# A transformer layer with linear attention: the branch moved beside the projections, three fill products in other PSUM banks, weight rounding spread over three engines, y's transposes moved ahead

## The diff under test

- Fill, step 1: `kv2`, `kv3` and `qT` of sequence 1 are written to three `fps` banks, with semaphores of their own, so that the projections wait for no `ring` bank. The sum of the low bits is made ahead of `apply_rest(1)`. The branch stands right behind `project_q(1)` and one `keep_busy` matmul of 512 columns in float32; `project_out(1)`, the feature sums and the rest sums of sequence 1 move behind it.
- The low-bit checks are cut anew: VectorE makes three of the five, ScalarE two. VectorE rounds 4 of the 11 chunks of 512 weight columns, GpSimd 5, ScalarE 2, and the waits for them stand ahead of the layer that reads them. VectorE's `sum_squares(2)` moves behind `norm_scale`, and one `phi_k_main` ahead of it.
- Every step with a tail: y's four transposes go to `ring` bank 2, right behind those of the state, ahead of the third tile of layer 1, where they were behind `apply_rest`, in `fps` bank 0. VectorE's add of x1 and y (`sum_z`) moves from behind `normalise` to between the second gate product and the first `gate_lo`; the variance (`var_of_z`) stays where it was.

The helpers left out only pick the bank and semaphore of `kv2`, `kv3` and `qT` in step 1 for their readers.

```diff
@@ -42,18 +42,19 @@
 RING = (
-    ("stateT", MIDDLE, 0), ("restT", MIDDLE, 1), ("xT", FRONT, 2), ("acc0", MIDDLE, 0), ("acc1", MIDDLE, 1),
+    ("stateT", MIDDLE, 0), ("restT", MIDDLE, 1), ("xT", FRONT, 2), ("yT", TAIL, 2), ("acc0", MIDDLE, 0), ("acc1", MIDDLE, 1),
     ("kv0", FRONT, 3), ("kv1", FRONT, 2), ("kv2", FRONT, 3), ("kv3", FRONT, 2), ("qT", FRONT, 0), ("out", MIDDLE, 1),
...
     ("a0", FFN, 0), ("b0", FFN, 1), ("a1", FFN, 2), ("b1", FFN, 3), ("a2", FFN, 0), ("b2", FFN, 1), ("a3", FFN, 2),
-    ("b3", FFN, 3), ("yT", TAIL, 0), ("two0", FFN, 1), ("two1", FFN, 2), ("two2", FFN, 3), ("two3", FFN, 0),
+    ("b3", FFN, 3), ("two0", FFN, 1), ("two1", FFN, 2), ("two2", FFN, 3), ("two3", FFN, 0),
     ("three0", FFN, 1), ("three1", FFN, 3), ("three2", FFN, 2), ("x1T", MIDDLE, 0), ("three3", FFN, 1), ("y", FFN, 3))
 FIRST_ONLY = {"xT": 2}
+ELSEWHERE = {(1, "kv2"), (1, "kv3"), (1, "qT")}
...
@@ -130,9 +132,8 @@
-        middle_of_rest = oh1 + 3 * N + 5 * N // 2
-        CHECKS = ((0, o3, 0), (o3, oh1, 1), (oh1, oh1 + 3 * N, 2), (oh1 + 3 * N, middle_of_rest, 3),
-                  (middle_of_rest, WN, 3))
+        to_act = oh1 + 5 * N // 2
+        CHECKS = ((0, o3, 0), (o3, oh1, 1), (oh1, to_act, 2), (to_act, oh2, 2), (oh2, WN, 3))
         w_hi = sb("w_hi", [P, WN], F32R)
...
@@ -266,13 +268,27 @@
-        def round_weights(eng, ops, part):
-            a, b = w_parts[part]
+        FRONT_BANK = {"kv2": 1, "kv3": 2, "qT": 3}
+        def front_bank(t, what):
+            return fps[:, FRONT_BANK[what], :] if is_step(t, 1) and what in FRONT_BANK else ring[:, bank_of(RING, what), :]
+        def wait_kv(eng, t, j):
+            if is_step(t, 1) and j >= 2:
+                eng.wait_ge(front_free, j - 1)
+            else:
+                eng.wait_ge(ring_free[bank_of(RING, f"kv{j}")], read(RING, t, f"kv{j}"))
+        W_CHUNKS = [(b - a) // N for a, b in w_parts]
+        def weight_chunks(eng, part, chunks):
             eng.wait_ge(ffn_w_loaded[part], 16 * LOADS[part])
-            for c in range(a, b, N):
-                op = ops.tensor_copy(w_hi[:, c:c + N], w_raw[:, c:c + N])
-            op.then_inc(w_hi_ready[part], 1)
+            for n in chunks:
+                c = w_parts[part][0] + n * N
+                yield w_hi[:, c:c + N], w_raw[:, c:c + N]
@@ -386,23 +402,27 @@
                         pe.wait_ge(qkv_w_ready, 7)
-                bank_wait(RING, ring_free, t, f"kv{j}")
+                if not (is_step(t, 1) and j >= 2):
+                    bank_wait(RING, ring_free, t, f"kv{j}")
                 for n, (x_part, w_part) in enumerate(((xnT_hi, w_qkv_hi), (xnT_hi, w_qkv_lo), (xnT_lo, w_qkv_hi))):
-                    mm = nc.tensor.matmul(ring[:, bank_of(RING, f"kv{j}"), 0:KV], x_part[:, j * P:(j + 1) * P],
+                    mm = nc.tensor.matmul(front_bank(t, f"kv{j}")[:, 0:KV], x_part[:, j * P:(j + 1) * P],
                                           w_part[:, 0:KV], start=(n == 0), stop=(n == 2))
-                mm.then_inc(ring_full, 1)
+                mm.then_inc(front_full if is_step(t, 1) and j >= 2 else ring_full, 1)
             def project_q(t):
-                bank_wait(RING, ring_free, t, "qT")
+                if not is_step(t, 1):
+                    bank_wait(RING, ring_free, t, "qT")
                 for n, (x_part, w_part) in enumerate(((xnT_hi, w_qkv_hi), (xnT_hi, w_qkv_lo), (xnT_lo, w_qkv_hi))):
-                    mm = nc.tensor.matmul(ring[:, bank_of(RING, "qT"), :], w_part[:, KV:], x_part[:, :],
+                    mm = nc.tensor.matmul(front_bank(t, "qT"), w_part[:, KV:], x_part[:, :],
                                           start=(n == 0), stop=(n == 2))
-                mm.then_inc(ring_full, 1)
+                mm.then_inc(front_full if is_step(t, 1) else ring_full, 1)
...
                     pe.wait_ge(q_lo_ready, t + 1)
+                elif is_step(t, 1):
+                    pe.wait_ge(q_front_ready, 1)
                 else:
@@ -543,11 +563,11 @@
                 pe.wait_ge(f_free[bank_of(FPS, "y")], read(FPS, t - 1, "y"))
-                bank_wait(FPS, f_free, t, "yT")
+                bank_wait(RING, ring_free, t, "yT")
                 for j in range(NT):
-                    mm = nc.tensor.transpose(fps[:, bank_of(FPS, "yT"), j * P:(j + 1) * P], yT[:, j * P:(j + 1) * P],
+                    mm = nc.tensor.transpose(ring[:, bank_of(RING, "yT"), j * P:(j + 1) * P], yT[:, j * P:(j + 1) * P],
                                              ident)
-                mm.then_inc(f_full, 1)
+                mm.then_inc(ring_full, 1)
@@ -583,11 +603,20 @@
                     if is_step(t, 2):
-                        for part in range(4):
-                            pe.wait_ge(w_hi_ready[part], 1)
+                        pe.wait_ge(w_out_loaded, 16)
+                        project_out(1)
+                        sums_of_q(1, 0)
+                        sums_of_q(1, 1)
+                        rest_of_q(1, 0)
+                        for f in (2, 3, 4):
+                            sums_of_q(1, f)
+                        rest_of_q(1, 1)
+                        pe.wait_ge(front_free, 2)
                         transpose_x1(1, 0)
...
                         keep_busy(256, 3)
+                    if is_step(t, 2):
+                        pe.wait_ge(w_hi_ready[0], W_CHUNKS[0])
                     if ffn:
@@ -599,6 +628,10 @@
                         transpose_rest(t)
+                    if is_step(t, B + 2):
+                        last_transposes()
+                    elif tail:
+                        transpose_y(t)
                     if is_step(t, 0):
@@ -607,13 +640,11 @@
                         apply_rest(t)
-                    if is_step(t, B + 2):
-                        last_transposes()
-                    elif tail:
-                        transpose_y(t)
                     if front:
...
                         project_kv(t, 1)
+                    if is_step(t, 2):
+                        pe.wait_ge(w_hi_ready[2], W_CHUNKS[2])
                     if ffn:
@@ -636,6 +667,9 @@
                         sums_of_q(t, 0)
+                    if is_step(t, 2):
+                        pe.wait_ge(w_hi_ready[1], W_CHUNKS[1])
+                        pe.wait_ge(w_hi_ready[3], W_CHUNKS[3])
                     if ffn:
@@ -684,9 +718,8 @@
-            def keep_busy(columns, bank=0):
-                ones = v_one[:, :, :, :].rearrange("p j h e -> p (j h e)")
+            def keep_busy(columns, bank=0, ones=v_one[:, :, :, :].rearrange("p j h e -> p (j h e)")):
                 nc.tensor.matmul(fps[:, bank, 0:columns], ones[:, 0:P], ones[:, 0:columns], start=True, stop=True)
@@ -699,27 +732,19 @@
                 apply_main(1)
+                pe.wait_ge(lo_sums_ready, 2)
+                pe.wait_ge(first_lo_ready, 3)
+                nc.tensor.matmul(fps[0:1, 0, 0:len(CHECKS)], half_c, lo_sums[:, :], start=True, stop=True)\
+                    .then_inc(lo_sums_added, 1)
                 apply_rest(1)
...
                 project_q(1)
-                pe.wait_ge(lo_sums_ready, len(CHECKS) - 1)
-                pe.wait_ge(first_lo_ready, 1)
-                nc.tensor.matmul(fps[0:1, 3, 0:len(CHECKS)], half_c, lo_sums[:, :], start=True, stop=True)\
-                    .then_inc(lo_sums_added, 1)
-                keep_busy(256)
-                pe.wait_ge(w_out_loaded, 16)
-                project_out(1)
-                sums_of_q(1, 0)
-                sums_of_q(1, 1)
-                rest_of_q(1, 0)
-                for f in (2, 3, 4):
-                    sums_of_q(1, f)
-                rest_of_q(1, 1)
...
             pe.wait_ge(lo_sum_ready, 1)
+            keep_busy(N, 0, sel_raw)
             lo_bits = pe.value_load(lo_sum[:, :].bitcast(mybir.dt.int32))
...
@@ -872,8 +909,7 @@
                 if is_step(t, 1):
-                    weights_low_bits(3)
-                    weights_low_bits(4)
+                    weights_low_bits(2)
                 if ffn:
@@ -886,6 +922,8 @@
                     load_table(ACT.Gelu)
+                if is_step(t, 1):
+                    copy_q(t)
                 if front:
@@ -897,7 +935,7 @@
                     gelu(t, 0, 1)
-                if front and not is_step(t, 0):
+                if front and not is_step(t, 0) and not is_step(t, 1):
                     copy_q(t)
@@ -931,12 +969,13 @@
                 if is_step(t, 1):
+                    round_weights(1, range(1))
+                    round_weights(3, range(3, 4))
                     x1_hi(t)
...
                     weights_low_bits(1)
-                    weights_low_bits(2)
                 if front and not is_step(t, 0) and not is_step(t, 1):
...
@@ -1036,14 +1076,17 @@
             def sum_z(t, par):
-                bank = bank_of(FPS, "yT")
+                bank = bank_of(RING, "yT")
                 if is_positive(t - 3):
                     dve.wait_ge(out_ready, t - 3)
-                dve.wait_ge(f_full, written(FPS, t, "yT"))
```

(89 more changed lines are left out.)

## The program it belongs to

```python
def attn(x, gamma, w_q, w_kv, w_out):
    # 8 heads of 16; rms_norm(x) = gamma * x / |x| * 128 ** 0.5
    q, k, v = heads(rms_norm(x) @ w_q), *heads(rms_norm(x) @ w_kv)
    q = taylor(q * 16 ** -0.5)          # [1, x, x (x) x * 0.5 ** 0.5]
    k = taylor(k)
    kv_state = einsum('bhnd,bhne->bhde', k, v)
    den = einsum('bhnd,bhd->bhn', q, k.sum(axis=2))
    out = einsum('bhnd,bhde->bhne', q, kv_state) / maximum(den, 1e-5)[..., None]
    return merge_heads(out) @ w_out

def ffn(x):
    h = silu(x @ w1.T * s1) * (x @ w2.T * s2)
    h = gelu(h @ h1.T * hs1)
    h = gelu(h @ h2.T * hs2)
    return h @ w3.T * s3

x = layernorm(x + attn(x))
return layernorm(x + ffn(x))
```

## Where the time went without the edit

| | before |
|---|---|
| median of 3 runs (range) | 560.39 us (559.06 to 560.48) |
| profiled execution: time, span | 558.12 us, 556.1 us |
| TensorE matmul busy | 536.8 us (97%) |
| TensorE weight load busy (overlaps) | 405.2 us (73%) |
| VectorE busy | 452.8 us (81%) |
| ScalarE busy | 457.5 us (82%) |
| GpSimd busy | 198.7 us (36%) |
| mean granted TensorE clock | 0.992 |
| chain that ended last | PE 90%, issue 1%, DVE 1%, ACT 1%, POOL 1% |

### One profiled run, no edit

The page is one execution under the profiler, slowest core; times in us unless marked ns, Lnnn a source line. Parts: engine busy times, 40 slices in busy tenths (PEclk is TensorE's granted clock), DMA queues, the critical chain, the costliest instruction groups (busy, mean ns, idle before and its releaser), DMA issues.

```text
span 556.1 us, 11605 instructions
## 1 busy us (share of the span) xinstructions
PE 536.8 (97%) x3580; PEld 405.2 (73%) x3580; DVE 452.8 (81%) x971; ACT 457.5 (82%) x943; POOL 198.7 (36%) x275
## 2 busy tenths in 40 slices
PE   7869999999999999999999999999999999999995
PEld 4445887768687786868777686877868687786774
DVE  5767869979797897978799797978889787988674
ACT  3966898888879888888979888797988889797774
POOL 3653434244343514435341443534144353310001
PEclk9988999999999999999999999999999999999999
DMA  8202100221111011111101111110111210010001
GB/s 273 80 22 58 57 2 21 40 58 39 58 31 44 19 38 57 38 57 38 39 18 38 57 38 57 35 43 16 44 51 38 57 38 19 1 33 6 4 18 38
DMA packets 28405, 23.81 MB, mean 43 GB/s; under 512 B 3552, under 2 KB 21472, under 8 KB 28384
## 3 DMA queue, kind: packets, MB, share of 16 engines
q1 hardware_dynamic: 28096, 23.43, 15.4%
q10 hardware_dynamic: 288, 0.10, 0.1%
HBM read 19.31 MB, written 4.22 MB: 42 GB/s over the span
## 4 chain that ended last, share of the span: by engine, by line
PE 90%; issue 1%; DVE 1%; ACT 1%; POOL 1%; POOLq 0%; DVEq 0%
PE fps L503 29%; PE fps L506 29%; PE ring L439 6%; PE ring L469 5%; PE ring L417 5%; PE ring L391 4%; PE ring L478 3%; PE ring L486 2%; PE ring L398 2%; PE fps L548 1%; PE fps L494 1%; PE ring L426 1%; PE ring L449 1%; DVE h L1071 1%; PE ring L456 0%
## 5 line engine op out<-in xcount | busy, mean ns | idle before, releaser
L503 PE MATMUL fps<-hid_hi,w_hi 128*128 128x512 f32 (+1 forms) x584 | 230.6, 396 | 0.0
L506 PE MATMUL fps<-hid_lo,w_hi 128*128 128x512 f32 (+1 forms) x584 | 227.3, 390 | 0.9 <-DVE hid_lo L1085 0.5
L503 PEld LDWEIGHTS fps<-hid_hi,w_hi 128*128 128x128 f32 x584 | 109.8, 188 | 26.0 <-issue 3.4
L823 ACT ACTIVATE hid_hi<-fps,col 128x512 fp32r<-128x512 f32 x127 | 89.7, 706 | 46.4 <-PE fps L506 46.3
L506 PEld LDWEIGHTS fps<-hid_lo,w_hi 128*128 128x128 f32 x584 | 109.8, 188 | 23.1 <-DVE hid_lo L1085 0.9
L1085 DVE TENSOR_TENSOR hid_lo<-fps,hid_hi 128x512 fp32r<-128x512 f32 x127 | 85.8, 684 | 18.6 <-ACT fps L825 18.0
L1071 DVE SCALAR_TENSOR_TENSOR h<-fps,col,gate_zo 128x512 f32<-128x512 f32 x64 | 47.6, 745 | 49.0 <-ACT gate_zo L810 42.8
L825 ACT ACTIVATE fps<-fps,col 128x512 f32<-128x512 f32 x127 | 86.0, 677 | 0.0
L774 ACT ACTIVATE phiT<-ring 128x512 f32<-128x512 f32 x127 | 77.2, 637 | 2.8 <-PE ring L417 1.4
L287 DVE TENSOR_TENSOR phi_k<-phi_k 128x896 f32<-128x896 f32 x64 | 67.9, 1084 | 0.2 <-ACT v_one L747 0.2
L1077 DVE TENSOR_TENSOR hid_lo<-h,hid_hi 128x512 fp32r<-128x512 f32 x64 | 54.4, 850 | 9.2 <-ACT hid_hi L815 7.6
(11 more groups left out here) (117 smaller groups left out, 936.5 us busy)
## 6 DMA issues: line engine op xcount, KB each, us to landing
x_res<-in_x SPq DMA_DIRECT2D x16, 256.0 KB, 3.9
x_nrm<-in_x SPq DMA_DIRECT2D x15, 256.0 KB, 2.8
out<-gate_zo SPq DMA_DIRECT2D x15, 256.0 KB, 2.4
x_cols<-in_xT SPq DMA_DIRECT2D x14, 256.0 KB, 2.7
rn_row<-rn_rows SPq DMA_DIRECT2D x14, 256.0 KB, 4.3
w_raw<-in_h SPq DMA_DIRECT2D x2, 1024.0 KB, 9.6
w_raw<-in_w SPq DMA_DIRECT2D x3, 256.0 KB, 4.3
sel_raw<-in_sel SPq DMA_DIRECT2D x1, 320.0 KB, 6.1
```

Source lines behind the costliest of these rows:

```text
L503: nc.tensor.matmul(out, w[:, o:o + P], hi, start=start, stop=False)
L506: return nc.tensor.matmul(out, w[:, o:o + P], lo, start=False, stop=stop)
L823: nc.scalar.activation(hid[1 - layer][0][:, m, :], fps[:, bank, :], ACT.Gelu, scale=scale)\
```

## Timing with the edit

New time over old: 0.9971, so close to no change.

| | before | after |
|---|---|---|
| median (range), 22 runs each | 559.18 us (557.24 to 560.85) | 557.62 us (556.53 to 559.15) |
| ratio (95% interval) | | 0.9971 (0.9962 to 0.9979) |
| profiled execution: time, span | 558.12, 556.1 us | 557.6, 555.1 us |
| TensorE matmul busy | 536.8 us (97%) | 536.5 us (97%) |
| VectorE / ScalarE / GpSimd busy | 452.8 / 457.5 / 198.7 us | 449.4 / 454.7 / 203.8 us |

The change makes the kernel 0.29% faster, 1.6 us (1.2 to 2.1 us by the interval).

A forecast was written before the change was run, and what follows sets the result against it. TensorE, busy throughout from 100 to 520 us, was taken as the bound, so the gain was sought in the fill: 1.2 + 1.2 - 0.3 = 2.1 us, 2.6 us with full branch overlap; predicted 557.8 us, range 555.2 to 561.0.

The forecast's parts named there:

- an earlier layer 1: Fill: layer 1 was to start from about 41.9 us instead of 43.08, a gain of 1.2 us.
- a higher clock: Fill, x1's transposes and layer 1: less idle time in one piece keeps the clock up, about 1.2 us more.
- 0.3 us lost in the drain: Kernel's end: moving the add of x1 and y delays the first low part by some 0.4 us; 0.3 us lost.
- 2.6 us with some more: Whole kernel: 2.1 us gained by the terms, 2.6 us with some more if the branch overlaps wholly.
- the bound of 0.3%: Whole kernel: the line between the outcomes faster by over 0.3% (chance 0.62) and within 0.3% (0.29).
- the main cause named for it: Fill: with the branch ahead of the attention output, x1's transposes no longer wait for it, where TensorE idled 4.1 us.
- the spread rounding brings nothing itself: Fill: spreading the rounding keeps VectorE off the path over the norm and itself gains nothing.
- the branch would be hidden by half: Fill, step 1: the branch overlaps the queued projections by about half; attention output from about 33.5 us, ended at 34.4.
- the strongest way to slower: Loop: later low parts of the gates reach layer 2 late in 14 steps, 0.3 us each, 4.2 us; about 562 us.

## Afterwards

### Why the time came out as predicted, and the step behind it did not

The prediction said 557.8 us by 1.2 us from an earlier layer 1, 1.2 us from a higher clock, and 0.3 us lost in the drain, 2.1 us in all and 2.6 us with some more. The time was 557.62 us against 559.18 us before, a gain of 1.6 us (ratio 0.9971, 0.9962 to 0.9979), which lies at the bound of 0.3% and under the forecast gain of about 2.6 us. The direction holds; the main cause named for it holds in part. That the time itself came within 0.2 us is luck: the gain was 1 us too large, and the kernel before, known by three runs as 560.39 us, measured 1.2 us less in 22.

**The main cause.** Two parts of the gain are shown: 0.89 us by a copy on ScalarE that comes earlier, and 0.3 to 0.6 us by the branch's place, with 0.53 us lost in the drain against them. The first part does not need the branch. With the branch alone put back to its old place, everything else new, the kernel took 557.76 and 557.36 us in two comparisons (ratios 0.9974 and 0.9972), by the medians no slower than the changed kernel (557.62 and 557.71 us). What that kernel shares with the changed one is the shorter load on ScalarE and the new orders. In all eight profiled executions with the new fill (the change with or without its part on y) the first product with the state starts 4.09 or 4.10 us after the state sums of step 0, in all three with the old fill after 4.98 or 4.99 us: 0.89 us. ScalarE did one low-bit check of 1.49 us directly ahead of the state copy; now it checks most of these columns behind the copy, and VectorE the others. Before, TensorE was idle for 0.79 us ahead of the state's transposes, for that copy, and for 0.26 us more for GpSimd's `st_rest`, which reads the copy; after, for neither. The prediction dismissed this step ("the spread rounding brings nothing itself") because it looked at VectorE and the rounding only; the timeline of ScalarE before would have shown it. This step alone was not run; that it is 0.89 us of the gain is read from the traces.

**What the medians hide.** A time is the span from the first to the last instruction and some 2 us more, and that rest was not the same: 2.50 us on average in the changed kernel, 2.06 us with the branch late, 2.66 us before, for reasons that no run shows. The spans alone average 556.36 us in the kernel before (72 executions), 555.22 us in the changed one (34) and 555.86 us with the branch late (21). So of 1.14 us gained in the span (0.87 to 1.40), 0.50 us (0.13 to 0.85) are there without the branch's new place and 0.64 us (0.27 to 1.02) come with it; on the one chip where both ran side by side it was 0.29 us, not clear of noise. The 0.50 us and the 0.53 us lost in the drain make 1.0 us gained in the fill without the branch, of which the earlier copy's 0.89 us is most.

**The branch.** It was said that the branch would be hidden by half, that it would hold up the attention output to 33.5 us, and that layer 1 would then start 1.2 us earlier. (The working has a slip: an attention output that starts at 33.5 us and takes 1.13 us ends at 34.6 us and not at 34.4, which makes it 1.0 us.) More of it was hidden: layer 1 started 1.81 us earlier. Put back late, the branch shows as 3.99 us of idle time; placed early, 0.4 to 0.85 us of it are left (without any branch the attention output starts 6.72 us after the first product with the state, in four executions with the early branch 7.13 to 7.57 us), since TensorE has the projections queued while its sequencer branches. x1's transposes start 0.9 to 1.2 us earlier than with the late branch. What failed is the step from this lead to time. The fill, from the state sums of step 0 to the first projection of sequence 2, took 33.36 us with the early branch and 33.77 and 33.80 us with the late one at the same length of half clock, so that 0.4 us are left. Two places where the lead goes are in the traces. With the late branch the stretch at half clock begins while TensorE is idle, and of its 6.8 us it cost 2.6 to 2.7 us (busy time of TensorE times what the clock lacked), against 3.1 us with the early one, where x1's transposes and layer 1 fall into it. And in the changed kernel's first profile TensorE waits 0.55 us in the state sums for GpSimd, whose work on the keys now stands behind the norms of sequence 2.

**The second chain, not in the prediction.** Idle time of TensorE was priced as if nothing else bound. In the kernel before with the branch taken out altogether, x1's transposes start 2.1 us earlier, yet the kernel took 559.64 us (ratio 1.0014, 0.9995 to 1.0033), because the projections of sequence 2 then wait 1.41 us for GpSimd's scaled columns, which hang on the norms of that sequence. In the kernel before, those columns were ready at 53.77 us and the projections began at 54.61: 0.84 us of slack, less than the gain looked for. And the chain did not stay where it was: without the branch the columns came 1.34 us later, counted from the state sums of step 0: VectorE's products of the key features now ran beside GpSimd's work, whose power for the norms took 1.85 us instead of 1.00. The change moves these norms ahead of other work on GpSimd, and they end at 41.18 us instead of 42.22. With the old orders of VectorE and GpSimd put back into the changed kernel, TensorE waited 2.70 us there and the kernel took 560.15 us, slower than the kernel before (ratio 1.0030, 1.0012 to 1.0048). Without the new orders the early branch is a loss.

**The clock.** It was said that less idle time keeps the clock up, for 1.2 us. No run shows that. All eleven profiled executions have a stretch at half clock (1.2 instead of 2.4 GHz) in the fill, at a start between 38 and 41 us, after idle times of TensorE between 1.6 and 4.1 us. It lasted 3.4 us in five of them and 6.8 us in six, and the changed kernel had either: 3.4 us with 32.57 us of fill and 6.8 us with 33.36. The mean granted clock of every execution is on record: 0.9916 on average in the kernel before (72) and 0.9920 in the changed one (34), a difference of 0.0004 (-0.0006 to 0.0013). Over 556 us that is 0.2 us of full clock, and 0.7 us at the upper bound; 1.2 us would be 0.0022. These means count the end of the kernel too, where TensorE has nothing left to do, so they bound the clock's share and don't size it.

**The drain and the loop.** It was said that the add of x1 and y between the gates costs nothing in the loop and 0.3 us in the drain. The mechanism holds and the size was small: 0.53 us, as the kernels with the add there took 52.09 to 52.12 us from step 16 to the end and those without it 51.56 to 51.59. In the last FFN step no projections stand between the layers, so 0.53 of the 0.68 us of the add go straight into the path. In the loop TensorE had no idle time, and the strongest way to slower, 0.3 us lost in each step, did not occur. What was put at nothing there is a gain: with y's part (its transposes and the add moved ahead) undone and the rest of the change kept, TensorE waited in every second step for a low part from VectorE ahead of the third layer, the stretch from the first projection of sequence 2 to step 16 took 448.62 us instead of 447.74 and 447.84, and the span was 0.61 us longer (0.12 to 1.15). With y's part alone in the kernel before the loop is as it was, and that kernel took 558.99 us (ratio 0.9994, 0.9980 to 1.0007).

### What to carry to other kernels

Idle time of the bottleneck engine is worth only as much as the slack of the next chain: before pricing a gap, look for what the same engine waits for next and how long before that its input was ready (here 0.84 us, of 2.1 us hoped for), and whether that chain gets slower when its work falls beside other work (here 1.34 us). When work is shifted between engines in a fill, read what stands ahead of each small copy that the bottleneck waits for; one check of 1.49 us on ScalarE cost TensorE 0.89 us by the traces. And where the clock of a stretch changes from one execution to the next by more than the effect, compare many executions with the change undone, by their spans as well as their times, and not two timelines.

### What the hardware showed that I had not expected

A branch on TensorE that depends on a loaded value costs about 4 us, not a fraction of one: 3.99, 4.06 and 3.79 us of idle time for issue where it stood late, 4.14 us in the kernel before, and 0.4 to 0.85 us where projections were queued ahead of it. The Trainium skill's page "Advanced Engine Details and Errata" (Control Flow Timing) puts a compare-and-branch at about 108 ns; what was measured here, with the load of the register and the jump into other code, is nearly forty times that, and the measurement decides. The section Sequencer Loop of the same page of the Trainium skill says that engine instructions are pushed into a queue while control instructions run in the sequencer; the trace agrees, as the projections ran on for most of the branch.

GpSimd's short operations take longer while VectorE runs its products of the key features (128x896, two inputs in SBUF). The power for `rstd` on 128x4 values took 1.78 us in the changed kernel, where such a product stands beside it, and 1.01 us with the old order, where none does; the power for `rn` took 1.00 us in the kernel before and 1.85 us with the branch taken out of it, where it fell beside the products. The Trainium skill's page "SBUF — State Buffer" (Who interferes with whom) says that a VectorE instruction with two SBUF inputs contends with a GpSimd instruction that reads SBUF; these pairs agree with it.
